# A DLRM tower with a two-layer CIN on eight cores: the later units' row gathers move forward among GpSimd's adds, and the MLP's weights load behind the last unit's spreading loads

## The chip, the cores and the metric

The kernel runs on all 8 cores of one Trainium2 chip, 64 of the 512 samples on each; the cores don't talk to each other. The metric is device time in microseconds of the slowest core, from a launch of the whole program. A run in the tables is one such execution, and the profile is of one further execution, shown from its slowest core (core 1) unless another is named.

## What is computed

Every sample has 39 ids. Each picks a row of 16 floats from its own table; these rows are x0 (39 fields by 16). Two CIN layers and a three-layer MLP follow:

```python
e = jnp.stack([tbl_f[ids[:, f]] for f in range(39)], axis=1)      # (512, 39, 16)
...
def _cin_layer(x0, xk, W, b):
    out = jnp.einsum('bhd,bmd,shm->bsd', xk, x0, W) + b[None, :, None]
    return jax.nn.relu(out)
x1 = _cin_layer(x0, x0, W1, b1)         # W1: 128 x 39 x 39
x2 = _cin_layer(x0, x1, W2, b2)         # W2: 128 x 128 x 39
z = jnp.concatenate([x1.sum(axis=-1), x2.sum(axis=-1)], axis=-1)
h = jnp.concatenate([z, dense_ctx], axis=1)
h = jnp.maximum(h @ W_top1 + b_top1, 0.0)
h = jnp.maximum(h @ W_top2 + b_top2, 0.0)
y = h @ W_top3
```

Everything is float32; layer 2 is done as three products of parts (high by high, high by low, low by high).

## The kernel before

**Tiles and units.** A core's 64 samples by 16 dimensions are 1024 columns, cut into 8 tiles of 128 (8 samples each). Tiles are fetched in five units of 1, 1, 2, 2 and 2 tiles (`UNIT_TILES`, L11), numbered 0 to 4 here: the fourth unit is unit 3 (tiles 4 and 5), the fifth is unit 4 (tiles 6 and 7).

**Fetching a unit.** GpSimd (POOL) gathers the unit's embedding rows with indirect DMAs (`gather`, L319 to L325): 3 for each of units 0 and 1, 5 for each of units 2, 3 and 4. The first three gathers of a five-gather unit count on one semaphore (`rows_early`), the last two on another (`rows_in`). SyncE (SP), which has one DMA queue and works strictly in order, then does `store_rows` (L249): after the three early gathers it stores their rows to a scratch in DRAM (L258), and after the last gather it stores all of them (L269). `spread_factors` (L272) waits for both stores and reads the scratch back in the layouts that layer 1 wants: `near` (one load, L277) and `far` (three loads of 280 KB for units 3 and 4, L281), the partner field of each pair.

**Layer 1 of a unit** is done while layer 2 of the unit before it runs. TensorE (PE) transposes `near` into x0 (`transpose_x0`, L383 to L389; the matmul is L387), VectorE (DVE) multiplies near by far seven times (`multiply_pairs`, L617; the operation is L627), and PE multiplies each result by the summed W1 (`layer1`, L391; the matmul is L395). ScalarE (ACT) turns the result into x1 (L548, L549).

**Layer 2 of a tile** is ten groups g of four fields (the last has three): three matmuls with 128x512 outputs each (L427, L428, L432). A letter in `KINDS` (L57) says who scales the group's result by x0: "A" groups are scaled by ACT into `prod` (L562) and added up by POOL (`add_products`, L327 to L339, five adds per tile for tiles 0 to 5, four for tile 6, three for tile 7); "V" groups are multiplied and added by DVE (L654). At g = 6 of the next tile PE transposes and sums both parts (`sum_x2`, L435; L455 and L461), for which it waits for the last add.

**The order of the work.** Each engine's order is written out by hand. PE goes through a unit's tiles group by group, and tables say behind which group (counted over the unit's tiles, ten per tile) the next unit's work stands: for units 3 and 4 the transposes stand behind group 1 (`T_AT`, L77), the seven pair products behind groups 1, 2, 4, 5, 7, 8 and 9 (`PAIRS_AT`, L79), the seven layer-1 matmuls behind groups 6, 7, 8, 10, 11, 12 and 13 (`L1_AT`, L80). So unit 3's layer 1 lies in tiles 2 and 3, and unit 4's in tiles 4 and 5. On POOL the gathers of units 0 to 2 come first. Those of units 3 and 4 are handed out one behind an add, by `GATHERS_BEHIND` (L89): behind the first three adds of tile 0, the first two of tile 1, the first three of tile 2 and the first two of tile 3. SP loads the MLP's weights (L306 to L312, 1.1 MB in seven DMAs) behind unit 3's `far` loads and ahead of unit 4's stores.

Of the kernel before, what the change touches and what calls it, by code (L numbers as in the profile page):

```python
# [11 lines left out]
UNITS = len(UNIT_TILES)  # L12
# [3 lines left out]
def gather_shapes(tile_batch):  # L16

    return [(n * tile_batch, P // (n * tile_batch), -(-FIELDS // (P // (n * tile_batch)))) for n in UNIT_TILES]


def build_tower(nc, dense_t, ids_base, table, routes, spread, w1_both, b_cin, w2_t, w_top1, b_top1,
# [10 lines left out]
    TILES = NS // P  # L32
    TB = P // D
    assert sum(UNIT_TILES) == TILES
    SHAPES = gather_shapes(TB)
    GATHER_START = [sum(n for _, _, n in SHAPES[:u]) for u in range(UNITS)]
    GATHERS = sum(n for _, _, n in SHAPES)
    UNIT_OF = [u for u in range(UNITS) for _ in range(UNIT_TILES[u])]
    UN_MOST = max(UNIT_TILES) * P
# [9 lines left out]
    assert WIDE >= FIELDS + SHIFTS - 1  # L49

    FIRST_BATCH, _, FIRST_GATHERS = SHAPES[0]
    FIRST_ROWS = [min(P, FIELDS * FIRST_BATCH - P * j) for j in range(FIRST_GATHERS)]
    assert UNIT_TILES[0] == 1
# [32 lines left out]
    FAR_FIRSTS = [[first for first, _ in parts] for parts in FAR_PARTS]  # L86

    GATHERS_FIRST = 3
    GATHERS_BEHIND = [3, 2, 3, 2] + [0] * (TILES - 4)  # L89
    assert sum(GATHERS_BEHIND) == sum(n for _, _, n in SHAPES[GATHERS_FIRST:])  # L90
    assert all(n <= adds for n, adds in zip(GATHERS_BEHIND, ADDS))

    WARM_UPS, WARM_COLS = (10, 4, 1), 256
# [23 lines left out]
    with ctx:  # L117
# [6 lines left out]
        def sem(name):  # L124
            return ctx.enter_context(nc.semaphore(name))
# [87 lines left out]
        hi_done = sem("hi_done")  # L213
# [27 lines left out]
        def early_gathers(u):  # L241

            return -(-(SHIFTS - 1) // SHAPES[u][1])
# [4 lines left out]
        def _(sp):  # L248
            def store_rows(u):  # L249

                batch, fields, gathers = SHAPES[u]
                un = batch * D
                sp.wait_ge(rows_early[u], 16 * early_gathers(u))
                again = early_gathers(u)
                ahead = gathers * fields - FIELDS
                if ahead == 0:
                    to = bass.AP(scratch[u].tensor, FIELDS * un, [[D, P], [P * D, again], [1, D]])
                    sp.dma_start(to, rows[u][:, 0:again * D].rearrange("p (j d) -> p j d", d=D)  # L258
                                 ).then_inc(scratch_in[u], 16)
                else:  # L260
                    for g in range(again):
                        first = max(0, ahead - g * fields)
                        n = min(fields, SHIFTS - 1 - g * fields) - first
                        to = bass.AP(scratch[u].tensor, (FIELDS + g * fields + first) * un, [[D, n * batch], [1, D]])
                        sp.dma_start(to, rows[u][first * batch:(first + n) * batch, g * D:(g + 1) * D]
                                     ).then_inc(scratch_in[u], 16)
                sp.wait_ge(rows_in[u], 16 * (gathers - early_gathers(u)))
                to = bass.AP(scratch[u].tensor, 0, [[D, P], [P * D, gathers], [1, D]])
                sp.dma_start(to, rows[u][:].rearrange("p (j d) -> p j d", d=D)).then_inc(scratch_in[u], 16)  # L269
                return 2 if ahead == 0 else again + 1  # L270
# [15 lines left out]
            def load_w2(c):  # L286
                sp.dma_start(w2[:, w2_chunks[c]], w2_t[:, w2_chunks[c]]).then_inc(w2_in[c], 16)
# [10 lines left out]
            for u in range(1, UNITS):  # L298
                stores = store_rows(u)
                if u == 1:  # L300
                    for c in W2_AFTER_STORE:
                        load_w2(c)
                    sp.dma_start(eye_sb[:], eye).then_inc(eye_in, 16)
                spread_factors(u, stores)
                if u == 3:
                    sp.dma_start(dense[:], dense_t).then_inc(mlp_in, 16)  # L306
                    sp.dma_start(wt1[:], w_top1[0:2 * P, :].rearrange("(k p) n -> p k n", p=P)).then_inc(mlp_in, 16)
                    sp.dma_start(wt1_dense[:], w_top1[2 * P:2 * P + DENSE, :]).then_inc(mlp_in, 16)
                    sp.dma_start(wt2[:], w_top2.rearrange("(k p) n -> p k n", p=P)).then_inc(mlp_in, 16)
                    sp.dma_start(wt3[:], w_top3).then_inc(mlp_in, 16)  # L310
                    sp.dma_start(bt1[:], b_top1).then_inc(mlp_in, 16)
                    sp.dma_start(bt2[:], b_top2).then_inc(mlp_in, 16)  # L312
# [4 lines left out]
        @block.gpsimd  # L317
        def _(pool):
            def gather(u, j):  # L319
                at = GATHER_START[u] + j  # L320
                n = FIRST_ROWS[j] if u == 0 else P
                nc.gpsimd.indirect_dma_start(  # L322
                    out=rows[u][0:n, j * D:(j + 1) * D], out_offset=None, in_=table,
                    in_offset=bass.IndirectOffsetOnAxis(ap=ids_sb[0:n, at:at + 1], axis=0)
                ).then_inc(rows_early[u] if j < early_gathers(u) else rows_in[u], 16)  # L325

            def add_products(tile, j):  # L327

                out = psum_g[:, tile % 2, :]
                pr = prod[:, tile % PROD_BUFS]  # L330
                pool.wait_ge(prod_done, a_before[tile] + j + 2)
                if j == 0:
                    if tile >= 2:
                        pool.wait_ge(x2_full, tile - 1)
                    before = pr[:, 0, :]
                else:
                    pool.wait_ge(added, adds_before[tile] + j)
                    before = out
                nc.gpsimd.tensor_tensor(out, before, pr[:, j + 1, :], ALU.add).then_inc(added, 1)  # L339

            pool.wait_ge(ids_in, 16)
            nc.gpsimd.tensor_tensor(ids_sb[:], ids_in_sb[:, 0, :], ids_in_sb[:, 1, :], ALU.add).then_inc(ids_based, 1)
            pool.wait_ge(ids_based, 1)
            for u in range(GATHERS_FIRST):
                if u == 2:
                    pool.wait_ge(l1_done, 1)
                for j in range(SHAPES[u][2]):
                    gather(u, j)
                if u < len(W2_AFTER_ROWS):
                    nc.gpsimd.memset(asked[:, u:u + 1], 0.0).then_inc(rows_asked, 1)  # L350
            later = [(u, j) for u in range(GATHERS_FIRST, UNITS) for j in range(SHAPES[u][2])]
            for tile in range(TILES):
                for j in range(ADDS[tile]):
                    add_products(tile, j)
                    if j < GATHERS_BEHIND[tile]:
                        gather(*later.pop(0))
# [449 lines left out]
```

## Time and profile before

| | us |
|---|---|
| three runs of the kernel before | 133.39, 133.54, 134.18 (median 133.54) |
| the profiled execution's own time | 132.62 |
| its span on the slowest core (core 1) | 130.8 |
| spans of the other cores | 120.9 to 128.3 |

| engine (core 1) | busy us | share of the span |
|---|---|---|
| TensorE matmuls (PE) | 103.7 | 79% |
| VectorE (DVE) | 66.9 | 51% |
| ScalarE (ACT) | 66.3 | 51% |
| GpSimd (POOL) | 72.2 | 55% |

The span runs from the first to the last instruction of a core; the own time of the execution is 1.8 us longer, since a start and an end lie around it. A busy share is an average over the span; what a stage waits for is read from the idle time ahead of an instruction (in square brackets, with the engine or DMA that ended it) and from the chain of waits.

### The profile page before, as it was taken

To read this page: it belongs to the slowest core of one execution; us is meant where nothing else is said; L and a number is where in the kernel's file an instruction comes from. 1 tells how busy PE (TensorE), PEld (TensorE's weight loads), DVE (VectorE), ACT (ScalarE), POOL (GpSimd) and SP (SyncE) were. 2 spreads that over 40 slices of the span, in tenths; PEclk is the share of its full clock that TensorE was granted. 3 is DMA by queue.
4 is the path that set the end of the run, shared out by engine and by line. 5 is a ranking of instruction groups with operands and counts; after the bars stand their busy time and mean duration, and the time that the engine had idled before them with its cause. 6 is when DMAs were issued, how large, how long until landed. Compare 5 with 4: busy or idle time off the path is not lost.

```text
span 130.8 us, 1626 instructions; the slowest of 8 cores (120.9 to 130.8 us)
## 1 busy us (share of the span) xinstructions
PE 103.7 (79%) x467; PEld 83.8 (64%) x467; DVE 66.9 (51%) x192; ACT 66.3 (51%) x221; POOL 72.2 (55%) x65
## 2 busy tenths in 40 slices
PE   6974998997005999708969997039999999999993
PEld 5853796685004788506757885027888888888792
DVE  0006172999200984610079975101999766875410
ACT  3000604898000764812737599003775898788611
POOL 1872003898995098700899499403564597949200
PEclk9997557999855599995999999655799999999999
DMA  4799983212126202149940000152000000000000
GB/s 37 189 182 274 287 184 112 53 10 10 15 69 193 56 0 4 13 107 223 204 105 8 8 5 5 28 194 88 0 0 0 8 0 3 0 0 0 0 0 5
DMA packets 11158, 8.76 MB, mean 67 GB/s; under 512 B 5149, under 2 KB 10077, under 8 KB 11149
## 3 DMA queue, kind: packets, MB, share of 16 engines
q1 hardware_dynamic: 10477, 8.48, 26.5%
q0 software_dynamic: 672, 0.17, 2.3%
q8 instruction: 4, 0.07, 0.2%
q14 instruction: 5, 0.04, 0.1%
HBM read 8.42 MB, written 0.23 MB: 66 GB/s over the span
## 4 chain that ended last, share of the span: by engine, by line
PE 47%; DMA 32%; POOL 11%; issue 2%; ACT 2%; SPq 2%; DVE 2%; POOLq 0%; DVEq 0%
DMA near<-x_scratch 7%; POOL rows L322 7%; DMA far<-x_scratch 7%; PE x_ps L395 7%; DMA rows<-table,ids_sb 7%; DMA routes_sb<-routes 6%; PE ya L432 6%; PE ya L427 6%; PE ya L428 5%; DMA x_scratch<-rows 4%; POOL psum_g L339 4%; PE yv L427 4%; PE yv L428 3%; PE yv L432 3%; PE ya L378 2%
## 5 line engine op out<-in xcount | busy, mean ns | idle before, releaser
L562 ACT ACTIVATE prod<-ya,x 128x128 f32<-128x128 f32 x187 | 52.7, 387 | 19.6 <-PE ya L432 18.2
L339 POOL TENSOR_TENSOR psum_g<-psum_g,prod 128x512 f32<-128x512 f32 x29 | 37.3, 1286 | 7.1 <-ACT prod L562 5.0
L654 DVE SCALAR_TENSOR_TENSOR acc<-yv,x,acc 128x128 f32<-128x128 f32 x109 | 30.8, 340 | 7.5 <-PE yv L432 7.5
L322 POOL DMA_INDIRECT rows<-table,ids_sb x21 | 24.0, 1142 | 15.2 <-PE x_ps L395 11.1
L627 DVE TENSOR_TENSOR far<-near,far 120x256 f32<-120x256 f32 (+1 forms) x28 | 17.2, 647 | 27.9 <-DMA far<-x_scratch 27.8
L339 POOL TENSOR_TENSOR psum_g<-prod 128x512 f32<-128x512 f32 x8 | 10.3, 1292 | 24.8 <-ACT prod L562 24.8
L427 PE MATMUL ya<-w_hi,x_hi 128*128 128x512 f32 (+1 forms) x47 | 23.0, 490 | 0.6 <-ACT x_hi L548 0.5
L432 PE MATMUL ya<-w_hi,x_lo 128*128 128x512 f32 (+1 forms) x47 | 20.0, 426 | 0.0
L428 PE MATMUL ya<-w_lo,x_hi 128*128 128x512 f32 (+1 forms) x47 | 19.7, 419 | 0.0
L395 PE MATMUL x_ps<-far,w1s 120*128 120x256 f32 (+1 forms) x70 | 17.6, 372 | 1.3 <-DVE far L627 1.3
L387 PE MATMUL x_ps<-routes_sb,near 40*128 40x40 f32 x7 | 1.6, 306 | 19.6 <-DMA near<-x_scratch 19.6
L427 PE MATMUL yv<-w_hi,x_hi 128*128 128x512 f32 (+1 forms) x33 | 15.5, 469 | 0.0
L395 PEld LDWEIGHTS x_ps<-far,w1s 120*128 120x128 f32 x70 | 12.6, 219 | 3.7 <-DVE far L627 1.8
L387 PEld LDWEIGHTS x_ps<-routes_sb,near 40*128 40x128 f32 x7 | 1.0, 191 | 21.3 <-DMA near<-x_scratch 20.9
L428 PE MATMUL yv<-w_lo,x_hi 128*128 128x512 f32 (+1 forms) x33 | 13.6, 411 | 0.0
L432 PE MATMUL yv<-w_hi,x_lo 128*128 128x512 f32 (+1 forms) x33 | 13.4, 408 | 0.0
L427 PEld LDWEIGHTS ya<-w_hi,x_hi 128*128 128x128 f32 x47 | 9.6, 205 | 3.2 <-ACT x_hi L548 1.1
L432 PEld LDWEIGHTS ya<-w_hi,x_lo 128*128 128x128 f32 x47 | 9.7, 206 | 2.6 <-DVE x_lo L632 0.3
L428 PEld LDWEIGHTS ya<-w_lo,x_hi 128*128 128x128 f32 x47 | 9.6, 205 | 1.4
L540 ACT COPY x<-x_ps 128x80 f32<-128x80 f32 (+1 forms) x4 | 0.9, 231 | 18.6 <-PE x_ps L387 18.6
L362 PE MATMUL x_ps<-warm 128*128 128x256 f32 x30 | 9.1, 468 | 1.2 <-DVE warm L677 1.2
L362 PEld LDWEIGHTS x_ps<-warm 128*128 128x128 f32 x30 | 6.9, 238 | 2.6 <-DVE warm L677 1.2
(60 smaller groups left out, 96.4 us busy)
## 6 DMA issues: line engine op xcount, KB each, us to landing
w<-w_t SPq DMA_DIRECT2D x4, 512.0 KB, 6.3
far<-x_scratch SPq DMA_DIRECT2D x6, 280.0 KB
wt<-w_top SPq DMA_DIRECT2D x2, 512.0 KB, 7.8
w<-w_both SPq DMA_DIRECT2D x1, 840.0 KB, 8.0
far<-x_scratch SPq DMA_DIRECT2D x3, 160.0 KB
w<-w_t SPq DMA_DIRECT2D x1, 448.0 KB, 4.4
far<-x_scratch SPq DMA_DIRECT2D x3, 140.0 KB
near<-x_scratch SPq DMA_DIRECT2D x3, 120.0 KB
```

The source lines that it names most:

```text
L322: nc.gpsimd.indirect_dma_start(out=rows[u][0:n, j * D:(j + 1) * D], out_offset=None, in_=table, in_offset=bass.IndirectOffsetOnAxis(ap=ids ...
L339: nc.gpsimd.tensor_tensor(out, before, pr[:, j + 1, :], ALU.add).then_inc(added, 1)
L362: nc.tensor.matmul(out, warm[:, 0:P], warm[:, 0:out.shape[1]], start=True, stop=True)
L378: last = nc.tensor.matmul(far_ps[t], spread_sb[:, t, :], x0m, start=True, stop=True)
L387: last = nc.tensor.transpose(x0_ps[:, q * FIELDS:(q + 1) * FIELDS], near[u][0:FIELDS, q * P:(q + 1) * P], ident)
L395: last = nc.tensor.matmul(x1_ps[:, 0:UNIT_TILES[u] * P], w1s[:, t, :], far[u][:, t, :], start=(t == 0), stop=(t == KT - 1))
L427: nc.tensor.matmul(out, hi, w2_hi[:, cols], start=True, stop=False)
L428: nc.tensor.matmul(out, hi, w2_lo[:, cols], start=False, stop=False)
L432: nc.tensor.matmul(out, x1_lo[:, tile * P:(tile + 1) * P], w2_hi[:, cols], start=False, stop=True).then_inc(yv_full if KINDS[tile][g] == " ...
L562: last = nc.scalar.activation(prod[:, tile % PROD_BUFS, k, j * S:(j + 1) * S], bank[:, j * S:(j + 1) * S], ACT.Copy, scale=x0_scalar(tile, ...
L627: nc.vector.tensor_tensor(far[u][:, t, :], near[u][:], factors, ALU.mult).then_inc(pairs_done, 1)
L654: nc.vector.scalar_tensor_tensor(out=half, in0=y, scalar=x, in1=half, op0=ALU.mult, op1=ALU.add).then_inc(macs, 1)
```

## The change

It renumbers who gathers when, and moves one block of SP's code. Of the ten late gathers, tile 0 now has four behind its adds, tile 1 three (the last of unit 3 and the first two of unit 4), tile 2 three, tile 3 none. SP issues the MLP's seven loads behind unit 4's `far` loads. `GATHERS_AHEAD` is 0, so its loop issues nothing.

```diff
@@ -86,8 +86,9 @@
     GATHERS_FIRST = 3
-    GATHERS_BEHIND = [3, 2, 3, 2] + [0] * (TILES - 4)
-    assert sum(GATHERS_BEHIND) == sum(n for _, _, n in SHAPES[GATHERS_FIRST:])
+    GATHERS_AHEAD = 0
+    GATHERS_BEHIND = [4, 3, 3] + [0] * (TILES - 3)
+    assert GATHERS_AHEAD + sum(GATHERS_BEHIND) == sum(n for _, _, n in SHAPES[GATHERS_FIRST:])
     assert all(n <= adds for n, adds in zip(GATHERS_BEHIND, ADDS))
@@ -302,7 +303,7 @@
                 spread_factors(u, stores)
-                if u == 3:
+                if u == UNITS - 1:
                     sp.dma_start(dense[:], dense_t).then_inc(mlp_in, 16)
@@ -349,6 +350,10 @@
             later = [(u, j) for u in range(GATHERS_FIRST, UNITS) for j in range(SHAPES[u][2])]
+            if GATHERS_AHEAD:
+                pool.wait_ge(hi_done, 1)
+            for _ in range(GATHERS_AHEAD):
+                gather(*later.pop(0))
             for tile in range(TILES):
```

On POOL, tile 1 begins with the add that has `psum_g<-prod` alone. Before, from there to the end of tile 1 (`L322` is a gather, `L339` an add):

```order
L339 TENSOR_TENSOR psum_g<-prod 128x512
L322 DMA rows<-table,ids_sb 128x16
L339 TENSOR_TENSOR psum_g<-psum_g,prod 128x512
L322 DMA rows<-table,ids_sb 128x16
L339 TENSOR_TENSOR psum_g<-psum_g,prod 128x512 x3
```

And now (`L323` is a gather, `L340` an add):

```order
L340 TENSOR_TENSOR psum_g<-prod 128x512
L323 DMA rows<-table,ids_sb 128x16
L340 TENSOR_TENSOR psum_g<-psum_g,prod 128x512
L323 DMA rows<-table,ids_sb 128x16
L340 TENSOR_TENSOR psum_g<-psum_g,prod 128x512
L323 DMA rows<-table,ids_sb 128x16
L340 TENSOR_TENSOR psum_g<-psum_g,prod 128x512 x2
```

Before, the second gather was unit 3's last; now the first one is, and the second and third belong to unit 4. Unit 4's last gather stands behind the third add of tile 2 (before: behind the second of tile 3).

On SP, from unit 3's stores on, the program before is:

```order
L258 DMA x_scratch<-rows 128x3x16
L269 DMA x_scratch<-rows 128x5x16
L277 DMA near<-x_scratch 120x1x256
L281 DMA far<-x_scratch 40x7x256 x3
L306 DMA dense<-dense_t 16x64
L307 DMA wt<-w_top 128x2x512
L308 DMA wt_dense<-w_top 16x512
L309 DMA wt<-w_top 128x4x256
...
L258 DMA x_scratch<-rows 128x3x16
L269 DMA x_scratch<-rows 128x5x16
L277 DMA near<-x_scratch 120x1x256
L281 DMA far<-x_scratch 40x7x256 x3
```

And now:

```order
L259 DMA x_scratch<-rows 128x3x16
L270 DMA x_scratch<-rows 128x5x16
L278 DMA near<-x_scratch 120x1x256
L282 DMA far<-x_scratch 40x7x256 x3
L259 DMA x_scratch<-rows 128x3x16
L270 DMA x_scratch<-rows 128x5x16
L278 DMA near<-x_scratch 120x1x256
L282 DMA far<-x_scratch 40x7x256 x3
L307 DMA dense<-dense_t 16x64
L308 DMA wt<-w_top 128x2x512
L309 DMA wt_dense<-w_top 16x512
L310 DMA wt<-w_top 128x4x256
```

The weights stood behind unit 3's far loads and stand behind unit 4's; nothing else moves on SP. PE, DVE and ACT have the same instructions in the same order as before.

## Rows read from the trace of the kernel before

**Rows 1.** Spans and granted TensorE clock of two cores

```profile
core 1: 130.8 us, clock 0.869
...
core 4: 128.3 us, clock 0.867
```

**Rows 2.** Waits, core 1: engine and line, what it waited for, us, times, longest

```profile
PE x_ps L387 <- DMA near<-x_scratch: 19.6, 3, 8.9
```

**Rows 3.** TensorE in order of time, core 1: start us, us, line, operation, [idle before]

```profile
59.35 0.43 PE L387 MATMUL x_ps<-routes_sb,near 40*128 40x40 f32 x2 [4.42 <-DMA near<-x_scratch]
...
66.65 0.70 PE L395 MATMUL x_ps<-far,w1s 120*128 120x256 f32 x2 [1.25 <-DVE far L627]
...
76.75 0.60 PE L455 MATMUL ya<-eye_sb,psum_g 128*128 128x128 f32 x4
...
87.23 0.43 PE L387 MATMUL x_ps<-routes_sb,near 40*128 40x40 f32 x2 [6.33 <-DMA near<-x_scratch]
```

**Rows 4.** The chain that ended last, core 1: start us, us, what

```profile
49.69 3.17 DMA rows<-table,ids_sb
52.88 1.90 DMA x_scratch<-rows
...
82.69 4.49 DMA near<-x_scratch
```

**Rows 5.** GpSimd in order of time, core 1

```profile
25.79 4.24 POOL L322 DMA_INDIRECT rows<-table,ids_sb  x1 [0.27 <-issue]
...
47.24 0.97 POOL L322 DMA_INDIRECT rows<-table,ids_sb  x1
...
49.69 0.96 POOL L322 DMA_INDIRECT rows<-table,ids_sb  x1 [0.16 <-POOL psum_g L339]
...
54.33 1.28 POOL L339 TENSOR_TENSOR psum_g<-psum_g,prod 128x512 f32<-128x512 f32 x1 [0.47 <-ACT prod L562]
...
68.89 0.97 POOL L322 DMA_INDIRECT rows<-table,ids_sb  x1 [0.16 <-POOL psum_g L339]
```

**Rows 6.** SyncE's DMA issues in order of time, core 1

```profile
54.80 0.71 SPq L277 DMA_DIRECT2D near<-x_scratch  x1
...
57.68 0.42 SPq L307 DMA_DIRECT2D wt<-w_top  x1
...
72.00 0.38 SPq L258 DMA_DIRECT2D x_scratch<-rows  x1
```

**Rows 7.** VectorE's first pair products of units 3 and 4, core 1

```profile
66.06 0.86 DVE L627 TENSOR_TENSOR far<-near,far 120x256 f32<-120x256 f32 x2 [9.91 <-DMA far<-x_scratch]
...
91.04 1.35 DVE L627 TENSOR_TENSOR far<-near,far 120x256 f32<-120x256 f32 x2 [8.92 <-DMA far<-x_scratch]
```

**Rows 8.** Windows of 2 us, core 1: busy per engine, granted clock, DMA share, GB/s

```profile
60.00:62.00 2.00, 2.00 (x5) 1.53 (x5) 0.00 (x0) 0.65 (x4) 0.00 (x0) 0.50 1.09 237
62.00:64.00 2.00, 2.00 (x9) 1.61 (x8) 0.00 (x0) 1.16 (x6) 1.29 (x1) 0.88 1.09 202
...
66.00:68.00 2.00, 1.35 (x6) 1.16 (x7) 1.94 (x7) 0.00 (x0) 1.82 (x3) 1.00 0.37 105
...
92.00:94.00 2.00, 2.00 (x9) 1.59 (x8) 2.00 (x7) 1.87 (x8) 0.94 (x1) 0.70 0.00 0
```

**Rows 9.** Core 2: TensorE's short wait for unit 2, and the window behind it

```profile
35.53 0.31 PE L387 MATMUL x_ps<-routes_sb,near 40*128 40x40 f32 x2 [1.71 <-DMA near<-x_scratch]
...
36.00:38.00 2.00, 2.00 (x7) 1.55 (x7) 0.75 (x1) 1.31 (x5) 1.68 (x2) 0.63 0.71 236
```

**Rows 10.** Core 6: SyncE issues unit 3's near load, VectorE gets its far data

```profile
47.54 0.71 SPq L277 DMA_DIRECT2D near<-x_scratch  x1
...
60.64 2.40 DVE L627 TENSOR_TENSOR far<-near,far 120x256 f32<-120x256 f32 x2 [11.40 <-DMA far<-x_scratch]
```

**Rows 11.** Core 0: unit 4's early store, issued when the third gather of tile 2 landed

```profile
58.16 0.97 POOL L322 DMA_INDIRECT rows<-table,ids_sb  x1 [0.16 <-POOL psum_g L339]
...
63.08 0.38 SPq L258 DMA_DIRECT2D x_scratch<-rows  x1
```

## The prediction

> **What bounds the kernel now.** I read the views in this order. First the spans and clocks of the cores: core 1 ends last, after 130.8 us at a mean granted clock of 0.869, and core 4 follows at 128.3 [rows 1]. Then the waits of TensorE, the busiest engine: 19.6 us in three waits for a unit's `near` load, ahead of the transposes on L387 [rows 2]. Then TensorE in order of time, to see which waits these are. The reader is to see 4.42 us ahead of unit 3's transposes (59.35), 1.25 us more at unit 3's first layer-1 matmul (66.65), where VectorE has no `far` data yet, and 6.33 us ahead of unit 4's (87.23) [rows 3]; the longest of the three, 8.9 us, belongs to unit 2 [rows 2], which the change leaves alone. The chain shows what such a wait hangs on: unit 3's last gather takes 3.17 us from issue to landing, the store to scratch 1.90 [rows 4], and `near`, issued at 54.80 [rows 6], releases TensorE at 59.35 [rows 3], 4.55 us later. So from the last gather's issue to the transposes it is 9.6 us, and the gather's place on GpSimd decides when that starts. Last, the windows: the clock behind each long wait is 1.2 GHz (0.50) and not 2.4 [rows 8].
>
> **Time base.** I work on core 1 in the profiled execution, whose own time is 132.62 us against its span of 130.8. The median of the runs is 133.54, 0.92 above; I add that at the end.
>
> **(a) Unit 3's last gather, one add earlier.** It stood at 49.69 and takes the place of the gather at 47.24 [rows 5]: 2.45 us. Landing, store and `near` follow it, so the wait of 4.42 us becomes 1.97, and the transposes come at 56.90. The fourth gather of tile 0 and the third of tile 1 cost GpSimd 0.97 each; tile 1's last add (54.33 to 55.61 [rows 5]) then ends near 55.9, still ahead of these transposes, and the sum that needs it is later yet. Gain 2.45, with bounds of 1.5 and 2.9.
>
> **(b) Unit 3's `far` data without the weights behind them.** `near` was issued at 54.80 and VectorE had the first `far` at 66.06: 11.26 us with 1.1 MB of weights issued from 57.68 on [rows 6, 7]. For unit 4, with nothing behind, it was 82.69 to 91.04: 8.35 us [rows 4, 7]. Without the weights unit 3's data come about 2.9 us earlier after an issue 2.45 us earlier, at about 60.7, while TensorE reaches that matmul at 65.40 - 2.45 = 62.95. The wait of 1.25 us goes: gain 1.25, and the cover is 1.7 us with the product (0.5) counted.
>
> **(c) Unit 4's gathers.** Its last gather now stands where the third of tile 2 stood, at 68.89 [rows 5]. That one landed by 72.00, when SyncE's store behind it went out [rows 6], 3.11 us later. With 1.92 for the store and 4.55 for `near` the data are there at 78.5 in the clock of the old trace. TensorE stood ready at 87.23 - 6.33 = 80.90 [rows 3], and 79.65 without wait (b). Both sides move by the 2.45 of (a), so it is 1.15 us in time and the whole 6.33 us wait goes. This is thin: on core 0 the landing took 4.92 us (58.16 to 63.08) [rows 11], which here would leave a wait of 0.7. Gain 6.33, with bounds of 5 and 6.33.
>
> **(d) The clock behind that wait.** The matmuls run at 0.50 from 87.23 until within the window 92 to 94, whose mean of 0.70 puts the rise at 93.2 [rows 3, 8]: 6.0 us of work at half pace, 3.0 us lost. If TensorE doesn't stop there, they come back. Gain 3.0.
>
> **(e) Unit 4's `far` data with the weights behind them.** This is the price. `near` of unit 4 is issued at 72.00 + 1.92 = 73.92, and with the weights right behind I take unit 3's 11.26 us: 85.2, and 85.7 with the first product. TensorE gets from the transposes to the first layer-1 matmul in 65.40 - 59.35 = 6.05 us in the stage of unit 3, of which 1.55 are lost to the low clock (the window 62 to 64 has 0.88, so the rise is at 62.5 [rows 3, 8]): 4.5 us. From 79.65 it is there at 84.15. A wait of 1.5 us arises. Bounds: with 8.35 us for the data there is none; with core 6's 13.1 us (47.54 to 60.64) [rows 10] it is 3.4. Behind such a short stop the clock fell on core 2 (1.71 us of idle, then a window at 0.63) [rows 9] and did not on core 1 behind 1.25 us (66 to 68 at 1.00) [rows 8]. I take 0.5 us for it, with bounds of 0 and 3.0. Cost 2.0.
>
> **(f) The clock behind unit 3's transposes.** The wait left is 1.97 us, near core 2's 1.71, and so I expect the same low stretch as now: 0, with bounds of 1.5 gained (no fall) and 1.5 lost (a fall as long as the one in (d)).
>
> **What else moves.** Tile 3 has no gathers left, which gives GpSimd about 2 us there. In tile 2 it has the same three as before; two adds of 1.28 behind the last end at about 72.6 [rows 5], and TensorE sums tile 2 at 76.75 [rows 3], 4.1 us later, 2.9 without (b). The MLP's weights still land while tiles 4 and 5 are worked on, and are used behind tile 7. These three cost nothing; if tile 2's cover went, each further us of gathering would cost one.
>
> **Sum.** 2.45 + 1.25 + 6.33 + 3.0 - 2.0 + 0 = 11.0 us. The span becomes 119.8, the execution 121.6, and with the 0.92 to the median **122.5 us**. By the same terms core 4 falls from 128.3 [rows 1] to about 117, so core 1 stays last.
>
> **A rule weighed.** The trace has unit 3's data 2.9 us later than unit 4's, with the weights in the same queue behind them [rows 4, 6, 7], while the DMA engines are busy all the time and move 237 GB/s [rows 8]. The Trainium skill (DMA: Bandwidth & Descriptors, "Queues, rings and completion order") says that each DMA engine takes one queue's descriptors in the order of its ring. By that alone loads issued behind `far` would take nothing from it, terms (b) and (e) would both be 0 and the time 121.7. The row speaks against it, and the sum goes by the row.
>
> **Rivals.**
> - *The weights don't delay `far`.* The 11.26 us of unit 3 would then be something else, such as other cores loading at the same time. For it: the loads stand in one queue in order. Against it: the 2.9 us, and core 6's 13.1. Then neither (b) nor (e) is there: 122.5 + 1.25 - 2.0 = 121.7 us.
> - *Unit 4's `near` comes late after all.* The cover is 1.15 us only. A landing as on core 0 and a `near` load slowed by as much (1.8 each) leave a wait of 2.4 us, and behind it a low clock that costs 1.5; the weights' term stays. 122.5 + 3.9 = 126.4 us.
> - *The time is the same.* TensorE's waits would have to come back elsewhere, as waits for GpSimd's adds with seven of the ten late gathers ahead of tile 2's and not five. Against it: 2.9 us of cover in tile 2. It takes a lost 11 us: 133.5.
> - *Slower: the gathers hold up GpSimd.* One gather of unit 2 kept it for 4.24 us and not 0.97 [rows 5], in a row of five that were issued one after the other. If the six in tiles 1 and 2 did so, now that three stand in each and unit 3's big loads run beside them, at 3.3 us more each, unit 4's last gather would come 19.8 us later. Beyond the cover of 1.15 us of (c) TensorE would wait 18.6 us: 122.5 + 18.6 = 141 us. It eats the whole gain from 2.0 us more per gather on, a mean of about 3 us. Against it: all ten gathers behind adds on core 1 take 0.95 to 0.97 (three of them stand in [rows 5]).
>
> **How the numbers follow.** Forecast 0.62; the weights don't delay 0.16; `near` late 0.15; same 0.04; slower 0.03. The range goes from 119.5 (no wait in (e), and 1.0 of the 1.5 us that (f) can give) to 126.5 (`near` late as above, or (e) at its upper bound with a clock that falls for long: 122.5 + 1.9 + 2.1). A change of about 1% is what a measurement of this kernel can tell from none. All cases but the last two are 5% and more faster: faster 0.94, same 0.03, slower 0.03.
>
> **What would show it.** In the new profile: unit 3's transposes wait about 2.0 us; its first layer-1 matmul doesn't wait; unit 4's transposes don't wait, and the clock stays at 1.00 through tiles 3 and 4 up to the `far` wait; VectorE's first `far` for unit 3 comes about 8.4 us after the issue of `near`, for unit 4 about 11.3; TensorE waits 1 to 3 us for unit 4's first product; the wait for unit 2 is as long as before. I am wrong if a wait of over 3 us is left ahead of unit 4's transposes, if TensorE waits for a sum of products (L455), or if gathers behind adds take over 2 us.

## The result and the profile after

| | median us | lowest to highest | runs |
|---|---|---|---|
| before | 133.47 | 131.73 to 134.82 | 10 |
| changed | 121.62 | 119.28 to 123.44 | 10 |

The ratio is 0.903, with a 95% interval of 0.8943 to 0.9117. The profiled execution of the changed kernel took 121.57 us. Its cores and clocks, beside [rows 1]:

```profile
core 0: 118.8 us, clock 0.890
core 1: 112.4 us, clock 0.934
...
core 7: 119.8 us, clock 0.915
```

Core 7 is now the slowest, not core 1. Its waits of TensorE, against [rows 2] (line numbers are 5 higher than before on TensorE and VectorE, 1 higher on GpSimd and SyncE: L392 are the transposes, L400 layer 1, L432 to L437 layer 2, L460 the sums, L632 the pair products, L323 the gathers):

```profile
PE x_ps L392 <- DMA near<-x_scratch: 9.4, 2, 8.4
...
PE x_ps L400 <- DVE far L632: 2.4, 3, 1.0
```

Three waits for `near` with 19.6 us have become two with 9.4, and of these 8.4 is the wait for unit 2, which the change doesn't touch. In order of time, against [rows 3]:

```profile
40.31 0.43 PE L392 MATMUL x_ps<-routes_sb,near 40*128 40x40 f32 x2 [8.39 <-DMA near<-x_scratch]
...
54.44 0.50 PE L437 MATMUL ya<-w_hi,x_lo 128*128 128x512 f32 x1 [0.54 <-DVE x_lo L637]
56.17 0.32 PE L392 MATMUL x_ps<-routes_sb,near 40*128 40x40 f32 x2 [1.00 <-DMA near<-x_scratch]
60.01 0.60 PE L460 MATMUL ya<-eye_sb,psum_g 128*128 128x128 f32 x4
60.66 0.60 PE L400 MATMUL x_ps<-far,w1s 120*128 120x256 f32 x2
...
65.38 0.70 PE L400 MATMUL x_ps<-far,w1s 120*128 120x256 f32 x2 [0.53 <-DVE far L632]
67.80 0.70 PE L400 MATMUL x_ps<-far,w1s 120*128 120x256 f32 x2 [1.03 <-DVE far L632]
...
77.06 0.31 PE L392 MATMUL x_ps<-routes_sb,near 40*128 40x40 f32 x2
...
82.56 0.70 PE L400 MATMUL x_ps<-far,w1s 120*128 120x256 f32 x2 [0.84 <-DVE far L632]
```

Three things are to be seen. The transposes of unit 4 (77.06) have no wait at all; they have none on any of the eight cores. Those of unit 3 (56.17) wait 1.00 us, elsewhere nothing (cores 1 and 2) to 4.23 (core 0). And layer 1 has waits for VectorE that it didn't have: two in the middle of unit 3's (0.53 and 1.03), one at the start of unit 4's (0.84; 2.24 on core 0).

The clock, in windows of 4 us on core 7, against [rows 8]:

```profile
56.00:60.00 4.00, 3.83 (x17) 3.08 (x18) 0.39 (x2) 2.73 (x11) 1.29 (x1) 1.00 0.45 143
...
76.00:80.00 4.00, 4.00 (x19) 2.96 (x18) 1.76 (x7) 3.43 (x14) 2.97 (x3) 1.00 1.09 234
80.00:84.00 4.00, 3.14 (x17) 2.15 (x15) 2.44 (x3) 2.15 (x10) 3.35 (x3) 1.00 0.49 115
```

It is 1.00 behind unit 3's transposes (0.50 before), behind unit 4's, and behind the 0.84 us stop at 82.56. Behind unit 4's transposes it is 1.00 on all eight cores. Behind unit 3's it still falls to 0.50 on cores 0 and 3, which waited 4.23 and 2.73 us there. The page's row shows it over the whole span, in slices of 3 us:

```profile
PEclk9998555999985559999999999999999999999999
```

The two low stretches left are 12 to 21 us and 36 to 45 us. The second is the one in and behind unit 2's wait.

The chain that ended last shows how the data come, against [rows 4]:

```profile
25.76 4.24 POOL rows L323
...
46.98 2.41 DMA rows<-table,ids_sb
49.41 1.91 DMA x_scratch<-rows
51.33 4.79 DMA near<-x_scratch
...
65.19 3.27 DMA rows<-table,ids_sb
68.47 1.89 DMA x_scratch<-rows
...
72.22 9.24 DMA far<-x_scratch
```

The first of these rows is a gather of unit 2 that takes 4.24 us, as one did before [rows 5]. Later the chain still runs through unit 3's `near`, but for unit 4 it no longer runs through `near`: it goes through `far`. SyncE issued `near` at 51.33 and 70.38 (the ends of the two stores in the chain). VectorE's products behind it, against [rows 6, 7]:

```profile
60.01 0.76 DVE L632 TENSOR_TENSOR far<-near,far 120x256 f32<-120x256 f32 x2 [3.62 <-DMA far<-x_scratch]
...
61.72 1.16 DVE L632 TENSOR_TENSOR far<-near,far 120x256 f32<-120x256 f32 x1
...
63.13 2.19 DVE L632 TENSOR_TENSOR far<-near,far 120x256 f32<-120x256 f32 x1
...
69.86 0.41 DVE L632 TENSOR_TENSOR far<-near,far 120x256 f32<-120x256 f32 x1
...
81.56 2.36 DVE L632 TENSOR_TENSOR far<-near,far 120x256 f32<-120x256 f32 x2 [3.21 <-DMA far<-x_scratch]
```

Unit 3's first `far` is used 8.68 us after the issue of `near` (11.26 before), unit 4's 11.18 (8.35 before): the weights' place has swapped the two. And the same product takes 0.41 us or 1.16 to 2.19 us. GpSimd beside it:

```profile
60.07 1.21 POOL L323 DMA_INDIRECT rows<-table,ids_sb  x1
61.29 1.29 POOL L340 TENSOR_TENSOR psum_g<-psum_g,prod 128x512 f32<-128x512 f32 x1
62.74 0.96 POOL L323 DMA_INDIRECT rows<-table,ids_sb  x1 [0.16 <-POOL psum_g L340]
63.72 1.31 POOL L340 TENSOR_TENSOR psum_g<-psum_g,prod 128x512 f32<-128x512 f32 x1
```

The product at 61.72 ends 0.30 us behind the end of the add at 61.29, the one at 63.13 ends 0.29 behind the end of the add at 63.72: each looks like a product that was let go when the add was over. The Trainium skill (SBUF — State Buffer, "SBUF: two separate sides") has a VectorE operation with two inputs in SBUF and a GpSimd operation that reads SBUF share one pair of ports, which one of them holds for its whole instruction. The rows agree, 0.41 us alone and 1.16 beside an add; the 2.19 is taken up in experiment 10.

**The account.** Core 1 before and core 7 after both had the long wait for unit 2 (8.87 and 8.39), so they can be laid side by side. From the start of one instruction of TensorE to the start of the next:

| from, to | before | after | saved |
|---|---|---|---|
| start to unit 2's transposes | 40.81 | 40.31 | 0.50 |
| to unit 3's transposes | 18.54 | 15.86 | 2.68 |
| to the sum of tile 1 | 5.23 | 3.84 | 1.39 |
| to unit 3's first layer-1 matmul | 2.07 | 0.65 | 1.42 |
| to its last | 7.57 | 9.79 | -2.22 |
| to the sum of tile 2 | 2.53 | 2.53 | 0.00 |
| to unit 4's transposes | 10.48 | 4.08 | 6.40 |
| to the sum of tile 3 | 6.50 | 3.84 | 2.66 |
| to unit 4's first layer-1 matmul | 0.65 | 1.66 | -1.01 |
| to its last | 7.29 | 8.05 | -0.76 |
| to the last matmul (128.76, 117.70) | 27.09 | 27.09 | 0.00 |
| together | 128.76 | 117.70 | 11.06 |

### The profile page after: what moved, and what is told of

Its sections match the earlier page's. It is cut to its first block, busy times and chain, and to the rows that moved or that the text cites. A ratio compares the mean times of both kernels' runs of the same rounds, so it can differ in the third digit from the quotient of the medians.

```text
span 119.8 us, 1626 instructions; the slowest of 8 cores (108.8 to 119.8 us)
## 1 busy us (share of the span) xinstructions
PE 101.0 (84%) x467; PEld 80.3 (67%) x467; DVE 68.0 (57%) x192; ACT 65.8 (55%) x221; POOL 72.7 (61%) x65
## 4 chain that ended last, share of the span: by engine, by line
PE 41%; DMA 35%; POOL 13%; issue 4%; SPq 2%; ACT 2%; DVE 1%; POOLq 0%; DVEq 0%
POOL rows L323 8%; DMA near<-x_scratch 8%; DMA far<-x_scratch 8%; DMA rows<-table,ids_sb 7%; DMA spread_sb<-spread 7%; PE x_ps L400 6%; DMA x_scratch<-rows 5%; PE ya L437 5%; POOL psum_g L340 5%; PE ya L432 4%; PE ya L433 4%; PE yv L432 3%; PE yv L437 3%; PE yv L433 3%; PE ya L383 3%
## 5 line engine op out<-in xcount | busy, mean ns | idle before, releaser
L340 POOL TENSOR_TENSOR psum_g<-psum_g,prod 128x512 f32<-128x512 f32 x29 | 37.4, 1288 | 6.7 <-ACT prod L567 4.4
L323 POOL DMA_INDIRECT rows<-table,ids_sb x21 | 24.2, 1152 | 15.6 <-PE x_ps L400 11.4
L632 DVE TENSOR_TENSOR far<-near,far 120x256 f32<-120x256 f32 (+1 forms) x28 | 17.7, 668 | 15.9 <-DMA far<-x_scratch 15.9
L432 PE MATMUL ya<-w_hi,x_hi 128*128 128x512 f32 (+1 forms) x47 | 21.9, 467 | 0.6 <-ACT x_hi L553 0.5
L400 PE MATMUL x_ps<-far,w1s 120*128 120x256 f32 (+1 forms) x70 | 18.3, 381 | 2.4 <-DVE far L632 2.4
L437 PE MATMUL ya<-w_hi,x_lo 128*128 128x512 f32 (+1 forms) x47 | 19.1, 406 | 0.5 <-DVE x_lo L637 0.5
L340 POOL TENSOR_TENSOR psum_g<-prod 128x512 f32<-128x512 f32 x8 | 10.6, 1320 | 13.6 <-ACT prod L567 13.6
L433 PE MATMUL ya<-w_lo,x_hi 128*128 128x512 f32 (+1 forms) x47 | 18.8, 399 | 0.0
L400 PEld LDWEIGHTS x_ps<-far,w1s 120*128 120x128 f32 x70 | 12.2, 220 | 6.8 <-DVE far L632 5.4
L432 PE MATMUL yv<-w_hi,x_hi 128*128 128x512 f32 (+1 forms) x33 | 14.9, 450 | 0.0
L437 PE MATMUL yv<-w_hi,x_lo 128*128 128x512 f32 (+1 forms) x33 | 13.1, 396 | 0.0
L437 PEld LDWEIGHTS ya<-w_hi,x_lo 128*128 128x128 f32 x47 | 9.1, 194 | 3.0 <-DVE x_lo L637 1.0
L432 PEld LDWEIGHTS ya<-w_hi,x_hi 128*128 128x128 f32 x47 | 9.0, 191 | 2.9 <-ACT x_hi L553 1.1
L433 PEld LDWEIGHTS ya<-w_lo,x_hi 128*128 128x128 f32 x47 | 9.0, 192 | 1.2
L392 PE MATMUL x_ps<-routes_sb,near 40*128 40x40 f32 x7 | 1.3, 265 | 9.4 <-DMA near<-x_scratch 9.4
L392 PEld LDWEIGHTS x_ps<-routes_sb,near 40*128 40x128 f32 x7 | 0.8, 157 | 11.0 <-DMA near<-x_scratch 10.3
L432 PEld LDWEIGHTS yv<-w_hi,x_hi 128*128 128x128 f32 x33 | 6.5, 196 | 1.6 <-DVE w_lo L679 0.3
```

Source lines behind the costliest of these rows:

```text
L323: nc.gpsimd.indirect_dma_start(out=rows[u][0:n, j * D:(j + 1) * D], out_offset=None, in_=table, in_offset=bass.IndirectOffsetOnAxis(ap=ids ...
L392: last = nc.tensor.transpose(x0_ps[:, q * FIELDS:(q + 1) * FIELDS], near[u][0:FIELDS, q * P:(q + 1) * P], ident)
L400: last = nc.tensor.matmul(x1_ps[:, 0:UNIT_TILES[u] * P], w1s[:, t, :], far[u][:, t, :], start=(t == 0), stop=(t == KT - 1))
L432: nc.tensor.matmul(out, hi, w2_hi[:, cols], start=True, stop=False)
L433: nc.tensor.matmul(out, hi, w2_lo[:, cols], start=False, stop=False)
L437: nc.tensor.matmul(out, x1_lo[:, tile * P:(tile + 1) * P], w2_hi[:, cols], start=False, stop=True).then_inc(yv_full if KINDS[tile][g] == " ...
```

## The experiments

Where a table or sentence gives a median, the kernel before ran beside it on the same chip: in the first group (experiments 1, 2, 4 and 5) 131.29 us (7 runs, 129.79 to 137.86), in the second (6, 7, 8 and 11) 133.32 (15 runs, 131.35 to 134.74), in the third (3, 9 and 10) 133.14 (9 runs, 131.02 to 134.02). Most runs of one kernel lie within 3 us of their median, three runs 6.5 to 7.8 us above it, and so a difference under 2 us is read from the trace and not from the time.

### The parts alone

**1. The weights alone.** The kernel before, with

```diff
-                if u == 3:
+                if u == UNITS - 1:
```

> The kernel before with the MLP's weights alone moved behind unit 4's far loads; the gathers stand where they stood. My theory (weights behind far delay it by about 2.9 us): unit 3's first far data come about 8.4 us after the issue of near and not 11.3, the 1.25 us wait at its first layer-1 matmul goes, unit 4's data take 11.3 us and cost TensorE at most 0.5 us, since it waits for unit 4's near load anyway: 1.1 us less, about 132.4 us. Rival (the weights don't delay far, something else in unit 3's stage does): both times stay, 133.5 us.

Measured: 132.52 us (4 runs, 130.42 to 134.23). On core 1 SyncE issued `near` at 54.03 and 82.35; VectorE's products of units 3 and 4 there:

```profile
62.36 1.08 DVE L627 TENSOR_TENSOR far<-near,far 120x256 f32<-120x256 f32 x2 [6.35 <-DMA far<-x_scratch]
...
65.79 2.19 DVE L627 TENSOR_TENSOR far<-near,far 120x256 f32<-120x256 f32 x1
...
93.01 2.89 DVE L627 TENSOR_TENSOR far<-near,far 120x256 f32<-120x256 f32 x2 [12.01 <-DMA far<-x_scratch]
```

8.33 us for unit 3 (8.3 to 9.8 over the cores), 10.66 for unit 4 (10.0 to 11.9): the `far` loads with the weights right behind them are the late ones, in whichever place the weights are. TensorE's wait at unit 3's first layer-1 matmul is gone; in its place are waits of 0.4 to 1.0 at later ones, behind products of up to 2.19 us. The waits of 5.9 to 8.2 us ahead of unit 4's transposes stay. No gain is seen in the time.

**2. The gathers alone.** The changed kernel with the weights back behind unit 3's loads:

```diff
-                if u == UNITS - 1:
+                if u == 3:
```

> The changed kernel with the weights back behind unit 3's far loads. My theory: unit 3's last gather earlier (2.45 us), unit 4's near wait gone (6.3) and the low clock behind it (3.0); unit 3's far wait stays near 1.3 us and unit 4 has none: 11.8 us less than before, 121.7 us, within 1 us of the full change. Rival (the two edits need each other, since without the weights' move unit 3's late far data push unit 4's stage back as well): 124 us or more.

Measured: 119.60 us (4 runs, 117.56 to 120.06), a ratio of 0.9202 (0.9054 to 0.935), 2.1 us less than I expected. Core 0, TensorE at unit 3:

```profile
53.42 1.09 PE L400 MATMUL x_ps<-far,w1s 120*128 120x256 f32 x2 [1.94 <-DVE far L632]
```

Its `near` was issued at 41.98 and the first product came at 52.95, 11.0 us later. The wait for unit 3's `far` is there (1.8 to 1.9 us on cores 0, 2, 4, 5 and 6, 1.2 on core 1, at most 0.3 at the first layer-1 matmul of cores 3 and 7), the one for unit 4's on no core. The two places of the weights cost about the same.

**3. The pair, once more, in the third group,** unchanged: the full change and the gathers alone beside each other.

> The changed kernel again, beside the next one on the same chip: 0.90 of the time before, and the yardstick for the weights' place.

> The gathers' move alone (weights behind unit 3's far loads), again. My theory now (moving the weights takes a delay of 2 to 3 us from unit 3's far loads and gives it to unit 4's; each costs TensorE 1 to 2 us of waiting): the same as the full change within 1.5 us. Rival (the weights' move gains, or loses, over 1.5 us): a ratio to the full change outside 0.985 to 1.015.

| | median us | lowest to highest | ratio to before | 95% |
|---|---|---|---|---|
| full change | 120.45 | 118.47 to 123.32 (5) | 0.9017 | 0.8919 to 0.9116 |
| gathers alone | 120.59 | 118.68 to 122.68 (7) | 0.9049 | 0.8956 to 0.9142 |

With the gathers of the change, moving the weights is worth nothing that can be measured: the intervals lie on each other.

**4. Only unit 3's last gather earlier.** The kernel before, with

```diff
-    GATHERS_BEHIND = [3, 2, 3, 2] + [0] * (TILES - 4)
+    GATHERS_BEHIND = [4, 1, 3, 2] + [0] * (TILES - 4)
```

> The kernel before with unit 3's last gather alone moved (four gathers in tile 0, one in tile 1; unit 4's three in tile 2 and two in tile 3 as before). My theory: the wait ahead of unit 3's transposes is shorter by 2.4 us and unit 4's stays at 6 to 8 us, because its gathers move along with the tiles: 131.1 us, and 129.6 if the clock then doesn't fall behind the shorter wait. Rival (unit 4's wait grows by what unit 3's shrinks): 133.5 us.

Measured: 129.36 us (6 runs, 128.15 to 130.67), a ratio of 0.9993 (0.985 to 1.0136) though the medians are 1.9 apart: by the time it is inconclusive. The trace is clear on where the gain stops. On core 2:

```profile
48.53 0.31 PE L387 MATMUL x_ps<-routes_sb,near 40*128 40x40 f32 x2 [1.55 <-DMA near<-x_scratch]
57.43 0.70 PE L395 MATMUL x_ps<-far,w1s 120*128 120x256 f32 x2 [4.25 <-DVE far L627]
80.20 0.43 PE L387 MATMUL x_ps<-routes_sb,near 40*128 40x40 f32 x2 [7.08 <-DMA near<-x_scratch]
```

Unit 3's wait for `near` has become 0.8 to 3.4 us, but part of what is won there is waited for again at the `far` data, which still have the weights behind them. Unit 4's wait keeps its 5.8 to 8.1 us.

**5. Only unit 4's gathers earlier,** all five of them, unit 3's where they were:

```diff
-    GATHERS_BEHIND = [3, 2, 3, 2] + [0] * (TILES - 4)
+    GATHERS_BEHIND = [3, 4, 3] + [0] * (TILES - 3)
```

> The kernel before with unit 4's last gather alone moved: tile 0 has three gathers, tile 1 four (the last two of unit 3 where they stood, then two of unit 4), tile 2 three, tile 3 none; the weights stand behind unit 3's far loads. My theory (the wait of 6.3 us and the low clock of 3.0 behind it): 9.3 us less, 124.2 us. Rival (only the wait counts, the clock's share was mis-sized): 6.3 us less, 127.2 us. Rival (GpSimd with four gathers in tile 1 holds up the sum of tile 1): TensorE would wait at L455, over 1 us.

Measured: 122.57 us (4 runs, 120.09 to 124.60), 8.7 less than before. Unit 4's wait for `near` is gone on all cores, the clock behind it is 1.00, and unit 3's is still there, on core 1 as the longest:

```profile
57.41 0.43 PE L387 MATMUL x_ps<-routes_sb,near 40*128 40x40 f32 x2 [5.34 <-DMA near<-x_scratch]
```

This is the core of the change: of the 11.7 us that all the gathers' moves are worth in this group (experiment 2), 8.7 come from unit 4's.

### The clock by itself

**6. Filling the wait, not shortening it.** The kernel before, with 13 matmuls on constant data (into a part of PSUM that nobody reads) ahead of the wait for unit 4's `near`:

```diff
             def transpose_x0(u):
-                pe.wait_ge(near_in[u], 16)
                 pe.wait_ge(x1_done, u)
+                if u == 4:
+                    warm_up(13, x1_ps[:, WARM_COLS:2 * WARM_COLS])
+                pe.wait_ge(near_in[u], 16)
```

> The kernel before, with 13 matmuls on constant data (results not used, into a free half of x1's bank) ahead of TensorE's wait for unit 4's near load, about 5.6 us of work inside a wait of 6 to 8 us. It leaves the wait as it is and changes only what the clock does behind it. My theory (the low clock behind that wait costs 1.5 to 3 us): granted clock 1.00 behind unit 4's transposes, 2.5 us less than before. Rival (the low clock is not on the path, VectorE and ScalarE would hold TensorE up anyway): clock up, time the same. Rival (the constant-data matmuls don't keep the clock): clock 0.50 as before, same time.

Measured: 131.59 us (11 runs, 128.50 to 138.08), a ratio of 0.9719 (0.9578 to 0.986), the medians 1.7 us apart. The data come no sooner, so this is the clock's share; I had expected 2.5 us. The interval shows that it is more than nothing, and leaves its size open (1.4 to 4.2% of the time). Two cores of its profile, windows of 2 us behind unit 4's transposes (core 6 at 83.71, idle for 1.95 us before; core 1 at 83.04, idle for 1.84):

```profile
84.00:86.00 2.00, 2.00 (x10) 1.64 (x10) 0.00 (x0) 1.27 (x5) 0.00 (x0) 1.00 0.40 135
```

```profile
84.00:86.00 2.00, 2.00 (x7) 1.56 (x6) 0.00 (x0) 1.14 (x4) 0.49 (x1) 0.55 0.40 129
```

The clock stays at 1.00 on six cores and falls on cores 1 and 2, behind stops of 1.84 and 1.71 us, while it stays up behind 1.95 us on core 6. In the kernel before, it is 0.50 for 4 to 6 us there on all eight. So term (d) is a cost of its own and not part of the wait; whether a stop under 2 us brings it is not settled by the stop's length.

### What the weights do

**7. The weights held back.** The changed kernel, and SyncE waits for unit 4's first `far` block before it issues the weights:

```diff
                 if u == UNITS - 1:
+                    sp.wait_ge(far_in[u][0], 16 * KS)
                     sp.dma_start(dense[:], dense_t).then_inc(mlp_in, 16)
```

> The changed kernel, with the MLP's weights issued only once unit 4's far loads have landed. My theory (weights behind far delay it): unit 4's first far data come 8.4 us after the issue of near and not 11.2, no wait at its first layer-1 matmul: 0.5 to 1 us less than the full change. Rival (the delay has another source): still 11 us.

Measured: 120.45 us (5 runs, 116.94 to 128.26). Core 0, first product of unit 4, and TensorE at unit 3:

```profile
70.15 1.00 DVE L633 TENSOR_TENSOR far<-near,far 120x256 f32<-120x256 f32 x2
```

```profile
53.69 0.70 PE L401 MATMUL x_ps<-far,w1s 120*128 120x256 f32 x2 [0.72 <-DVE far L633]
56.12 0.70 PE L401 MATMUL x_ps<-far,w1s 120*128 120x256 f32 x2 [1.04 <-DVE far L633]
```

`near` of unit 4 was issued at 61.24; the product, 8.9 us later, has no idle time of VectorE ahead of it, and TensorE waits for unit 4's `far` on no core. Over the cores the first product comes 8.1 to 9.7 us after `near`, where it was 10.1 to 12.1 in the changed kernel. So (e) is a cost of the weights' bytes, which move at the same time as the loads issued ahead of them, and it can be had back. The kernel before shows it in one queue. On its core 1 the first of the weights' loads was issued behind the three `far` loads:

```profile
57.17 0.47 SPq L306 DMA_DIRECT2D dense<-dense_t  x1
dense<-dense_t SPq DMA_DIRECT2D x1, 4.0 KB, 6.3
```

It landed 6.3 us later, at 63.5, while VectorE could use its first `far` data only from 66.06 on [rows 7]. What isn't separated: all eight cores load their weights at about the same time, and experiments 1 and 7 move them on all cores at once, so a part of the delay may come from the other cores' weights. The time didn't follow: in this profile three cores had the wait of over 8 us for unit 2, and the waits in the middle of unit 3's layer 1 stayed.

**8. Five gathers in tile 0 and two in tile 2, weights held back.** The last gather of unit 3 and all five of unit 4 move one place forward.

```diff
-    GATHERS_BEHIND = [4, 3, 3] + [0] * (TILES - 3)
+    GATHERS_BEHIND = [5, 3, 2] + [0] * (TILES - 3)
...
+                    sp.wait_ge(far_in[u][0], 16 * KS)
```

> As weights_gated, with all five gathers of unit 3 behind tile 0's adds (5, 3, 2 gathers in tiles 0, 1 and 2). My theory: the wait ahead of unit 3's transposes (1.0 to 4.2 us by core in the changed kernel) goes on all but one or two cores, and with it the low clock behind it on cores 0, 3 and 4; unit 4's near has 2.4 us more cover: 1.5 to 3 us less than weights_gated. Rival (the slowest core is the one that waits 8 us for unit 2, and its wait for unit 3 was only 1.0 us): 1 us less or nothing.

Measured: 115.02 us (5 runs, 113.24 to 117.16), the fastest here. Both waits for `near` behind unit 2's are gone on all cores. TensorE's wait for `near` on the slowest one, core 1, is that for unit 2:

```profile
PE x_ps L393 <- DMA near<-x_scratch: 2.4, 1, 2.4
```

It is 5.4 less than experiment 7. The earlier gathers took away unit 3's wait for `near` (there 0.9 to 3.4 us on seven cores, 0.91 on the slowest, core 7); the rest can't be told apart from the long wait for unit 2, which no core of this profile had and three of that one.

**9. The same gathers, the weights at their old place.** As 8, without the wait and with `if u == 3:`.

> Five gathers of unit 3 in tile 0 (5, 3, 2), with the weights where they stood before the change, behind unit 3's far loads, not gated. My theory: unit 3's far loads take 10 to 11 us from the issue of near but start 2.4 us earlier than in the changed kernel, so that TensorE's wait at unit 3's first layer-1 matmul is under 1 us: 115 to 116.5 us, so the weights' place is worth at most 1.5 us once the gathers are early. Rival (the gated weights carried the gain of that kernel): 118 us or more.

Measured: 118.66 us (7 runs, 115.92 to 118.98). What I expected missed, and the rival was right. Core 0, where `near` was issued at 41.47:

```profile
54.92 2.16 DVE L632 TENSOR_TENSOR far<-near,far 120x256 f32<-120x256 f32 x2 [5.76 <-DMA far<-x_scratch]
```

```profile
56.80 1.22 PE L400 MATMUL x_ps<-far,w1s 120*128 120x256 f32 x2 [4.26 <-DVE far L632]
```

13.45 us from `near` to the first product (10.1 to 12.1 on the others), and a wait of 4.26 us. The weights' place, worth nothing in 3, is worth about 3.6 us here (118.66 against 115.02, in two groups with 133.14 and 133.32 for before): with `near` no longer late, the late `far` is waited for in full on core 0. How much of it is the place and how much the held-back issue was not separated.

### The slow products, and the wait for unit 2

**10. No gathers beside unit 3's products.** As 8, with

```diff
-    GATHERS_BEHIND = [5, 3, 2] + [0] * (TILES - 3)
+    GATHERS_BEHIND = [5, 5] + [0] * (TILES - 2)
```

> As gathers_532_gated, with all of unit 4's gathers behind tile 1's adds (5, 5 and 0), so that tile 2 has adds but no gathers. VectorE's pair products of unit 3 lie in tile 2; they take 0.41 us undisturbed and 1.2 to 2.4 in the changed kernel. Theory A (they are held up by GpSimd's adds, whose operands lie in SBUF as theirs do): still over 1 us, TensorE's short waits of 0.4 to 0.5 us stay, 115 us. Theory B (by the gathers): the products fall to 0.4 us, the waits go, 0.5 us less. Rival: tile 1 with five gathers delays its sum and costs up to 1 us.

Measured: 116.28 us (5 runs, 114.36 to 118.25). Core 0, unit 3's products, with adds beside them but no gathers:

```profile
50.41 1.17 DVE L633 TENSOR_TENSOR far<-near,far 120x256 f32<-120x256 f32 x1
52.54 0.46 DVE L633 TENSOR_TENSOR far<-near,far 120x256 f32<-120x256 f32 x1
53.12 1.50 DVE L633 TENSOR_TENSOR far<-near,far 120x256 f32<-120x256 f32 x1
```

The adds alone make 1.2 to 1.5 us of 0.41; the product of 2.19, on seven cores of the changed kernel, is gone; and TensorE's waits in the middle of unit 3's layer 1 are gone on all eight (core 7 has 0.95 us at the first matmul). So both have a part: an add holds a product up, and the products of about 2.2 us come only where gathers stand among the adds. A gather isn't enough by itself. In the 14 profiles 94 single products of units 3 and 4 began 0.4 us into a gather; 61 of them took 2.17 to 2.20 us and 33 took 0.41, such as the one at 69.28 before, within the gather of 68.89 [rows 5]. What decides between the two stays open. The time didn't gain.

**11. Filling the wait for unit 2.** As 8, with five matmuls on constant data behind unit 2's stores:

```diff
+                if u == 2:
+                    pe.wait_ge(scratch_in[u], 32)
+                    warm_up(5, x1_ps[:, WARM_COLS:2 * WARM_COLS])
+                pe.wait_ge(near_in[u], 16)
```

> As gathers_532_gated, with 5 constant-data matmuls on TensorE ahead of the wait for unit 2's near load, once its stores have landed (so that the clock is up again when the data come). On the slowest core 4 to 5 us of low clock stand behind that wait. My theory: 1 to 2 us less than gathers_532_gated. Rival (cores with a short wait are delayed by up to 2 us and become the slowest): the same or 1 us more.

Measured: 115.13 us (7 runs, 112.15 to 116.29), the same as 8, where I had expected 1 to 2 us less. What TensorE still waits behind the five is 0.6 us or less (2.1 on core 5). In 8 the clock was 0.50 behind these transposes on cores 1, 3, 5 and 7, for 3 to 7 us; here it is 1.00 behind them on every core but 5. In the profiles the slowest core is 1.8 us shorter (112.6 and 110.8 us); the medians don't show it.

## Why the prediction was right, and where it wasn't

The time (122.5 predicted, 121.62 measured) and the main mechanism held: earlier gathers take away the waits for `near`, and the low clock behind unit 4's goes with its wait. By its own steps, with the account's rows:

- **(a) 2.45 us, measured 2.68**, and 0.50 that core 7 had ahead of unit 2's transposes. The wait is 1.00 and not 1.97, since the last gather landed in 2.41 us and not in 3.17; a stop of 0.54 for `x_lo` stands ahead of it instead. Experiment 4 has the same sign in the trace, and shows that alone it is partly lost again.
- **(b) 1.25 us, came as 1.42 and was paid back.** The `far` data came in 8.68 us (8.4 predicted) and the first layer-1 matmul doesn't wait. What the step left out is the stage behind: it took 2.22 us longer, 1.56 of it in the two waits for slow products. I counted 0.5 us for a product and took it for a constant, though two of the next ones in the trace of before took 1.13 and 1.31 us (67.89 and 71.59). Data that come 6 us earlier (60.01, not 66.06) put the products beside earlier adds and gathers of tile 2, and there the fourth took 2.19 us and not 0.41. The weights alone (1) and the gathers alone (2, 3) show the same: net, the move of the weights brings nothing.
- **(c) 6.33, measured 6.40.** The wait is gone on every core. The landing took 3.27 (3.11 predicted), the cover held. Experiment 5 shows it by itself.
- **(d) 3.0, measured 2.66.** Experiment 6 separates it from the wait: the data as late as before, the clock kept up on six cores, a ratio of 0.9719.
- **(e) -2.0, measured -1.77**, though put together otherwise: `far` came 11.18 us after `near` (11.3 predicted), the wait was 0.84 and not 1.5, no clock fell, and 0.76 was lost behind it where I had 0. Over the cores the wait was smaller than the 1 to 3 us that I named as a sign: 2.24 us on core 0, 0.8 to 0.9 on three, none on four. Experiment 7 takes the wait away by holding the weights back.
- **(f) 0, measured 1.39.** The stop was 1.00 us and the clock didn't fall; the bound had 1.5. On cores 0 and 3, with longer stops, it did fall.

So (f) and the 0.50 of the start, 1.9 us together, stand against the 2.2 us lost in unit 3's layer 1, and the sum of 11.0 came out as 11.06 with two steps that missed: that it came so near is luck. That core 1 would stay last was wrong as well; core 7 was last, the one that met the slow gather of unit 2 (below). Two figures of the forecast don't fit its own terms: with (e)'s bound of 3.0 for the clock the range would end at 126.9 and not 126.5, and the chance of the same time is 0.04 in one place and 0.03 in the other.

Of the rivals, the first (the weights don't delay `far`) came nearer to the time than the forecast (121.7), and fell by the trace: 11.18 us for unit 4 with the weights behind it and 8.68 for unit 3 without, the reverse of before, and the same swap in experiment 1. The Trainium skill (DMA: Bandwidth & Descriptors, "Queues, rings and completion order") has each DMA engine take one queue's descriptors in the order of its ring; by that alone loads issued later would take nothing from earlier ones. The same section says that a later descriptor may finish its write before an earlier one, and `dense` in experiment 7 was in before `far`. The traces disagree with the zero that ring order alone would give: where VectorE waited for them, the first `far` data came a median of 8.6 us after `near` with no weights behind and 10.5 with them. The second (`near` late) came on no core. The third and the fourth fell too: no wait for a sum of products, and each gather behind an add took 0.95 to 1.21 us on core 7.

## What to carry to other kernels

Find the load that a stalled engine waits for and follow it back to the instruction that starts it: here the gathers' places among another engine's adds held 9 of 11 us, 2.7 of them a clock that stayed low behind the stop. When a wait goes, price what now runs side by side and did not before, the other engine's operations on the same memory too, and don't take a duration from a stage where they stood apart. Hold bulk loads behind a semaphore until the loads that gate the computation are in; in these runs it paid nothing that could be measured while something else was late, and some 3.6 us once nothing was (115.0 us in all, against 121.6 for this change).

## What the hardware showed unexpectedly

- **One slow gather makes the longest wait, and VectorE stands beside it.** Unit 2's gathers are issued one after the other. In 11 of the 112 cores of the 14 profiles one of them kept GpSimd for 4.16 to 4.24 us, and exactly on those 11 TensorE waited 7.8 to 8.9 us for unit 2; on the others the longest took 1.48 to 2.87 and the wait was 4.4 us or less. It is the gather at 25.76 in the chain of the changed kernel, and the one at 25.79 before [rows 5]. Which core it hits changes from run to run, 0 to 3 cores a profile. Of the nine profiles that have one, such a core is the last in seven; in the other two a core without one ends 0.3 and 0.5 us later. VectorE beside it, on core 7 of the changed kernel, and the gather and VectorE on core 4:

```profile
25.55 2.21 DVE L679 TENSOR_TENSOR w_lo<-w,w_hi 128x1024 fp32r<-128x1024 f32 x2
27.68 1.49 DVE L632 TENSOR_TENSOR far<-near,far 120x128 f32<-120x128 f32 x7
```

```profile
26.05 2.23 DVE L679 TENSOR_TENSOR w_lo<-w,w_hi 128x1024 fp32r<-128x1024 f32 x2 [0.62 <-ACT w_hi L580]
26.63 1.47 POOL L323 DMA_INDIRECT rows<-table,ids_sb  x1 [0.30 <-issue]
```

  In all 11 the gather began 0.21 to 0.28 us into an unbroken run of VectorE on operands in SBUF, two subtractions and then seven products, and ended 0.81 to 0.83 us after the run (29.17 and 30.00 on core 7). Where it began 0.46 to 0.58 us into such a run, as on core 4, it took 1.46 to 1.58. Of unit 2's gathers ahead of GpSimd's first add, all 216 that took over 1.2 us overlap one of these subtractions, and those that overlap nothing of the kind took 0.94 to 0.95. So the slow gather looks like one that VectorE holds up, and the core that it hits is the one where the two meet at that moment. This is read from the traces; no experiment moved VectorE's work, and why 0.2 us and 0.5 us differ is open. It is the largest wait left.
- **Loads come later with others issued right behind them** (in their own queue, and on the other cores at the same time; experiment 7 doesn't separate the two): where VectorE waited for it, the first `far` came 7.7 to 10.4 us after `near` with nothing behind (median 8.6) and 9.1 to 13.5 with 1.1 MB behind (median 10.5).
- **The same product, 0.41 us or up to 2.20:** 0.41 undisturbed, 1.2 to 1.5 beside adds of GpSimd, and 0.41 or about 2.2 when it begins within a gather (experiment 10).
- **Two stops of about the same length, two clocks:** 1.00 behind 1.95 us, 0.55 behind 1.84 us, in one profile.
